# Layer pairs written out, wi and wo of a dense layer in one slab, and three changes of order inside attention and expert layers

**Profile.** The page is one execution under the profiler, slowest core; times in us unless marked ns, Lnnn a source line. Parts: engine busy times, 40 slices in busy tenths (PEclk is TensorE's granted clock), DMA queues, the critical chain, the costliest instruction groups (busy, mean ns, idle before and its releaser), DMA issues.

```text
span 714.7 us, 12482 instructions
## 1 busy us (share of the span) xinstructions
PE 674.9 (94%) x4388; PEld 619.7 (87%) x4388; DVE 500.3 (70%) x1188; ACT 396.9 (56%) x715; POOL 15.6 (2%) x29
## 2 busy tenths in 40 slices
PE   7998999999999899999998999999799989999994
PEld 5998999999999889788887988899798878888894
DVE  6978859678685965588735886377487538864585
ACT  4343654747456365177536666476465547655663
POOL 1000000000000000010000000000000000000000
PEclk9999999999999999999999999999999999999998
DMA  8834345373544714073331433216253404452121
GB/s 306 290 113 177 133 177 215 132 265 113 200 143 166 255 66 188 0 270 118 133 133 41 168 144 133 83 68 219 79 188 125 158 2 140 148 196 83 31 103 45
DMA packets 15644, 102.72 MB, mean 144 GB/s; under 512 B 2548, under 2 KB 2848, under 8 KB 6112
## 3 DMA queue, kind: packets, MB, share of 16 engines
q1 hardware_dynamic: 12400, 91.35, 35.8%
q0 software_dynamic: 1936, 9.86, 3.5%
q10 hardware_dynamic: 1248, 0.74, 0.5%
HBM read 101.13 MB, written 0.81 MB: 143 GB/s over the span
## 4 chain that ended last, share of the span: by engine, by line
issue 66%; PE 25%; DVE 5%; ACT 2%; POOL 1%; DMA 1%; ACTq 0%; DVEq 0%; POOLq 0%
PE bank L1168 6%; PE bank L1170 6%; PE bank L1169 6%; PE bank L1262 3%; PE bank L1305 2%; DVE w_lo L694 1%; DMA iota<-in_iota 1%; POOL rs_out L347 1%; DVE prod L753 1%; DVE elu L855 0%; ACT elu L443 0%; ACT elu L448 0%; PE bank L1246 0%; DVE elu L812 0%; ACT w_hi L392 0%
## 5 line engine op out<-in xcount | busy, mean ns | idle before, releaser
L392 ACT ACTIVATE w_hi<-raw 128x2304 fp32r<-128x2304 f32 (+2 forms) x82 | 161.5, 1990 | 14.4 <-PE bank L1170 13.2
L694 DVE TENSOR_TENSOR w_lo<-raw,w_hi 128x2304 fp32r<-128x2304 f32 (+3 forms) x61 | 142.2, 2333 | 20.6 <-ACT w_hi L392 19.9
L1168 PE MATMUL bank<-act_hi,w_hi 128*128 128x256 f32 (+2 forms) x384 | 115.0, 300 | 7.1 <-DVE act_lo L720 5.0
L1168 PE MATMUL bank<-w_hi,hid_hi 128*128 128x384 f32 (+1 forms) x328 | 112.9, 344 | 2.8 <-DVE hid_lo L1130 2.3
L1168 PE MATMUL bank<-w_hi,act_hi 128*128 128x384 f32 x312 | 108.9, 349 | 3.2 <-ACT h_nat L417 1.4
L1170 PE MATMUL bank<-act_hi,w_lo 128*128 128x256 f32 (+2 forms) x384 | 108.8, 283 | 2.2 <-issue 2.2
L1170 PE MATMUL bank<-w_hi,hid_lo 128*128 128x384 f32 (+1 forms) x328 | 110.0, 335 | 0.0
L1169 PE MATMUL bank<-w_lo,hid_hi 128*128 128x384 f32 (+1 forms) x328 | 109.8, 335 | 0.0
L1169 PE MATMUL bank<-act_lo,w_hi 128*128 128x256 f32 (+2 forms) x384 | 108.6, 283 | 0.0
L1170 PE MATMUL bank<-w_hi,act_lo 128*128 128x384 f32 x312 | 105.1, 337 | 0.0
L1169 PE MATMUL bank<-w_lo,act_hi 128*128 128x384 f32 x312 | 105.1, 337 | 0.0
(11 more groups left out here) (146 smaller groups left out, 938.9 us busy)
## 6 DMA issues: line engine op xcount, KB each, us to landing
raw<-in_slabs SPq DMA_DIRECT2D x74, 1152.0 KB, 5.2
av<-in_avec POOLq DMA_DIRECT2D x8, 768.0 KB, 4.4
bias<-dist_dram POOLq DMA_DIRECT2D x1, 2304.0 KB, 9.9
raw<-in_slabs SPq DMA_DIRECT2D x6, 288.0 KB, 2.9
res<-in_x SPq DMA_DIRECT2D x2, 384.0 KB, 3.6
av<-in_a POOLq DMA_DIRECT2D x1, 768.0 KB, 4.5
out<-v_nat SPq DMA_DIRECT2D x2, 384.0 KB, 2.4
raw<-in_slabs SPq DMA_DIRECT2D x2, 312.0 KB, 3.1
```

What stands on the lines that cost most here:

```text
L392: nc.scalar.activation(w_hi[0:rows, r, 0:n], raw[0:rows, r, 0:n], ACT.Copy)\
L694: nc.vector.tensor_tensor(w_lo[0:rows, r, 0:n], raw[0:rows, r, 0:n], w_hi[0:rows, r, 0:n].bitcast(F32), ALU.subtract)\
L1168: nc.tensor.matmul(to, a_hi, b_hi, start=start, stop=False)
```

**Timings so far.**

| | before |
|---|---|
| median of three runs | 719.83 us (719.34 to 720.0) |
| the profiled execution | 716.37 us, span 714.7 us |
| TensorE busy | 674.9 us (94%) |
| VectorE busy | 500.3 us (70%) |
| ScalarE busy | 396.9 us (56%) |
| granted TensorE clock, mean | 0.992 |

**Task.**

```python
for i in range(4):
    nx = t5_layer_norm(h, ln1[i])            # w * x * rsqrt(mean(x*x) + eps)
    q, k, v = nx @ attn_q[i], nx @ attn_k[i], nx @ attn_v[i]     # 12 heads of 64
    attn = softmax(q k^T + bias)
    h = h + (attn v) @ attn_o[i]
    nx = t5_layer_norm(h, ln2[i])
    y = relu(nx @ ffn_wi[i]) @ ffn_wo[i]     # 96 wide
    if i in (1, 3):
        y = y + moe_ffn(nx, gate_w, w1, w2)  # top 2 of 8 experts, each 96 wide
    h = h + y
return t5_layer_norm(h, ln_f)
```

**Modification.** The loop over layer pairs is written out on the queue of loads, ScalarE, VectorE and TensorE, so that slab numbers and semaphore values are constants. A pair has 23 slabs where it had 24: wo of the dense layer lies behind wi in one slab. The split of the next slab of weights no longer stands between two residual additions. The program of the last layer drops the two slabs, the turning and the splitting for a layer that doesn't follow. `turn_probs(4)` stands before `context(3)`. In a norm `act_high` of a half now stands before the squares of that half's later block, and after attention VectorE takes `act_low` before `rms_start`. Four filling matmuls after the first part of wi are gone, and a wait for the logits stands later.

```diff
-PAIR_SLABS = 24
+PAIR_SLABS = 23
...
             def norm_begin(m, weight):
                 squares(m, 0)
+                act_high(m, 0, weight)
                 squares(m, 1)
-                act_high(m, 0, weight)
                 squares(m, 2)
 
             def norm_end(m, weight, row=None, between=None):
+                act_high(m, 1, weight)
                 squares(m, 3)
-                act_high(m, 1, weight)
...
-            with act.Fori(0, L // 2) as it:
+            for it in range(L // 2):
...
-                    split_pos(it, p0 + 10)
+                    if par == 1:
+                        split_pos(it, p0 + 10)
                     norm_begin(m + 1, ln2(ly))
...
-                        split_pos(it, p0 + 11)
+                        split_pos(it, p0 + 10)
...
-                    split_pos(it, PAIR_SLABS)
-                    split_pos(it, PAIR_SLABS + 1)
-                    norm_begin(m + 2, ln1(ly + 1))
+                    if ly + 1 < L:
+                        split_pos(it, PAIR_SLABS)
+                        split_pos(it, PAIR_SLABS + 1)
+                        norm_begin(m + 2, ln1(ly + 1))
+                    else:
+                        for g in range(3):
+                            squares(m + 2, g)
...
-            with own.loop(0, L // 2, 2 * dense + 11) as it:
+            for it in range(L // 2):
...
-                                (o_part, ly * 2 + 2), (slab_used, pair_slab(it, p0 + 8))],
-                               between=lambda: split_half(it, p0 + 10, 0))
+                                (o_part, ly * 2 + 2), (slab_used, pair_slab(it, p0 + 8))])
+                    act_low(m + 1, 1, ln2(ly))
                     rms_start(m + 1)
-                    act_low(m + 1, 1, ln2(ly))
...
-                        split_half(it, p0 + 10, 1)
                         add_blocks(m + 2, ln1(ly + 1),
...
-                    split_half(it, p0 + 10, 1)
+                    split_pos(it, p0 + 10)
...
-                        if f == 2:
-                            split_pos(it, p0 + 12)
                     expert_low(KC - 1)
-                    split_pos(it, PAIR_SLABS)
+                    split_pos(it, p0 + 12)
+                    if ly + 1 < L:
+                        split_pos(it, PAIR_SLABS)
...
-            with pe.Fori(0, L // 2) as it:
+            for it in range(L // 2):
...
                     value(3)
+                    turn_probs(ly, 4)
                     context(ly, 3)
-                    turn_probs(ly, 4)
...
-                    keep_busy(4)
                     turn_tokens(m + 1, 1)
...
-                            if f == 1:
-                                pe.wait_ge(logitT_ready, it + 1)
...
                             if f == 1:
+                                pe.wait_ge(logitT_ready, it + 1)
...
-                        turn_tokens(m + 2, 0)
+                        if ly + 1 < L:
+                            turn_tokens(m + 2, 0)
```

More of the change, by code:

```diff
@@ L42 @@
 GNN_SLABS = 4 * GH
-PAIR_SLABS = 24
-SLABS = GNN_SLABS + L // 2 * PAIR_SLABS + 2
+PAIR_SLABS = 23
+SLABS = GNN_SLABS + L // 2 * PAIR_SLABS
 REL = 2 * N - 1
@@ L48 @@
 BIG = 3e38
-FIRST_POS = (0, 10)
-WI_POS = (8, 18)
-WO_POS = (9, 23)
+FIRST_POS = (0, 9)
+WI_POS = (8, 17)
+WO_POS = (8, 22)
+WO_AT = (KC * F, 0)
 WI_WIDTH = (F, F + NE)
-W1_POS, W2_POS = 19, 21
-AHEAD = 2
+W1_POS, W2_POS = 18, 20
 LAST_BANKS = (6, 4, 5)
@@ L257, in build @@
         base_lo_ready = sem("base_lo_ready")
+        wi_full = sem("wi_full")
         logitT_ready = sem("logitT_ready")
@@ L278, in slab_shape @@
         def slab_shape(pos):
-            if pos in WI_POS:
-                return P, KC * WI_WIDTH[WI_POS.index(pos)]
-            if pos in WO_POS:
+            if pos == WI_POS[0]:
+                return P, KC * F + D
+            if pos == WI_POS[1]:
+                return P, KC * WI_WIDTH[1]
+            if pos == WO_POS[1]:
                 return F, D
@@ L294, in cols, with slot, pair_round @@
             return slice(half * HALF, (half + 1) * HALF)
-        def pair_round(it, pos):
-            return it * (PAIR_SLABS // RING) + (GNN_SLABS // RING + pos // RING + 1)
         def pair_slab(it, pos):
             return it * PAIR_SLABS + (GNN_SLABS + pos)
+        def slot(it, pos):
+            return pair_slab(it, pos) % RING
+        def pair_round(it, pos):
+            return pair_slab(it, pos) // RING + 1
         block = ctx.enter_context(nc.Block())
@@ L321, in load_pos @@
                 rows, n = slab_shape(pos)
-                r = pos % RING
+                r = slot(it, pos)
                 sp.wait_ge(lo_ready[r], pair_round(it, pos) - 1)
@@ L325, in load_pos @@
                     .then_inc(raw_loaded[r], 16)
[L327 to L330, removed]
+            for it in range(L // 2):
+                for pos in range(PAIR_SLABS):
                     load_pos(it, pos)
@@ L395, in split_pos @@
             def split_pos(it, pos):
-                split(it * (PAIR_SLABS // 4) + (GNN_SLABS // 4 + pos // 4), pos % 4, *slab_shape(pos))
+                split(*divmod(pair_slab(it, pos), RING), *slab_shape(pos))
             def act_high(m, half, weight=None):
@@ L636, in _ @@
                     if par == 0:
-                        act.wait_ge(slab_used, pair_slab(it, WI_POS[0] + 1))
+                        act.wait_ge(wi_full, it + 1)
                         nc.scalar.activation(hid_hi[0:F, KC, :], bank[0][0:F, 0:N], ACT.Relu)\
                             .then_inc(base_hi_ready, 1)
-                        split_pos(it, p0 + 11)
+                        split_pos(it, p0 + 10)
                         norm_begin(m + 2, ln1(ly + 1))
@@ L698, in split_pos @@
             def split_pos(it, pos):
-                split(pair_slab(it, pos), pos % 4, *slab_shape(pos))
+                split(pair_slab(it, pos), slot(it, pos), *slab_shape(pos))
             def split_half(it, pos, half):
-                r, n = pos % 4, SLAB // 2
+                r, n = slot(it, pos), SLAB // 2
                 at = slice(half * n, half * n + n)
-                dve.wait_ge(hi_ready, pair_slab(it, pos + 1))
+                dve.wait_ge(hi_ready, pair_slab(it, pos) + 1)
                 ins = nc.vector.tensor_tensor(w_lo[:, r, at], raw[:, r, at], w_hi[:, r, at].bitcast(F32),
@@ L968, in context_low, with add_blocks @@
                     .then_inc(ctx_lo_ready, 1)
-            def add_blocks(m, weight, announced, scale=False, between=None):
+            def add_blocks(m, weight, announced, scale=False):
                 for g, (full, value) in enumerate(announced):
@@ L981, in add_blocks @@
                     ins.then_inc(res_ready, 1)
-                    if g == (3 if scale else 2):
+                    if g == (3 if scale else 2) and weight is not None:
                         act_low(m, 0, weight)
-                    if g == 2 and between is not None:
-                        between()
             def gate_weights(it, between):
@@ L1018, in _ @@
             act_low(1, 0, ln1(0))
-            dense = 1 + H + 1
-            with own.loop(0, L // 2, 2 * dense + 11) as it:
+            for it in range(L // 2):
                 for par in range(2):
@@ L1145, in _ @@
                             expert_scaled(f + 4)
-                        if f == 2:
-                            split_pos(it, p0 + 12)
                     expert_low(KC - 1)
-                    split_pos(it, PAIR_SLABS)
-                    add_blocks(m + 2, ln1(ly + 1),
+                    split_pos(it, p0 + 12)
+                    if ly + 1 < L:
+                        split_pos(it, PAIR_SLABS)
+                    add_blocks(m + 2, ln1(ly + 1) if ly + 1 < L else None,
                                [(out_part, it * 5 + 4), (slab_used, pair_slab(it, W2_POS + 1)),
@@ L1418, in low_part @@
                     def low_part(pos):
-                        pe.wait_ge(lo_ready[pos % RING], pair_round(it, pos))
+                        pe.wait_ge(lo_ready[slot(it, pos)], pair_round(it, pos))
                     low = lambda m_: lambda k: pe.wait_ge(act_lo_ready, m_ * KC + (k + 1))
@@ L1425, in _ @@
                     low_part(p0)
-                    r = p0 % RING
+                    r = slot(it, p0)
                     by_features(bank[0][:, 0:N], r, 0, P, ready=low(m), chunks=early)
@@ L1443, in feature @@
                             low_part(pos)
-                        last = by_features(bank[FEATURE_BANK[n]][:, 0:N], pos % RING, c * P, (c + 1) * P)
+                        last = by_features(bank[FEATURE_BANK[n]][:, 0:N], slot(it, pos), c * P, (c + 1) * P)
                         last.then_inc(slab_used if c == 2 else qk_part, 1)
@@ L1452, in value @@
                             low_part(pos)
-                        last = by_tokens(g, pos % RING, act_hi, act_lo, bank[VALUE_BANK[g]][:, 0:HALF])
+                        last = by_tokens(g, slot(it, pos), act_hi, act_lo, bank[VALUE_BANK[g]][:, 0:HALF])
```

(33 more changed lines are left out.)

**Predicted.** TensorE was taken to bound the layers, with only its few gaps to win or lose. 3.7 + 5.2 + 1.8 - 3.2 - 1.6 = 5.9 us took 719.8 to 714.0 us, range 708.5 to 718.3.

**Outcome.** Faster: a run takes 2.6% less time than it did.

The kernel after takes 700.18 us (median of four runs, 699.65 to 700.92), the kernel before 719.66 us in the same comparison. The ratio is 0.9744, with a 95% interval of 0.9719 to 0.9769. By the ratio that is 18.4 us less (the two medians lie 19.5 us apart), three times the gain that was forecast, and outside the forecast range.

A forecast was written before the change was run, and what follows sets the result against it.

The forecast's parts named there:

- the list of gaps: TensorE hardly stops inside attention, so only its few gaps, at the turn of the loop and the norms, can change.
- the turn of the loop: Between layer pairs: two TensorE stops that no engine explains, 1.5 and 2.2 us, vanish in straight code; 3.7 us won.
- `turn_probs(4)`: In attention, ahead of `context(3)`: covers the 2.0 us wait for v, but the turned probabilities' copy has less time; counted nothing.
- losses: New norm order: 0.8 us at each start of attention, about 0.4 us after it, four layers; 3.2 and 1.6 us lost.
- the residual addition: After attention, last block: no half split ahead and ScalarE free earlier for the high part; 1.3 us in four layers, 5.2 us.
- the rest of the dense layers and the last turning: Half split ahead of the dense layer's additions and useless turning in the last layer: together worth about 1.8 us.
- The way to the other side: Written-out code stops all along the layers, say seven times 1.5 us; costs 10 us, ends at 724 us; chance of slower 0.07.

**Why the prediction was wrong.**

The direction was right, the size was not: a gain of 5.9 us was forecast, and the comparison gives 18.4 us (18.1 us in the layers of the traces). TensorE bounds the layers, and its gaps were the right place to look.

**The step that failed** is the list of gaps. The forecast looked for them at the turn of the loop and at the norms only. Of the 12.2 us between it and the traces, 8.1 us stand in three places to which it gave no term of their own: 3.2 us at the first part of wi, 2.9 us among the experts, and 2.0 us at `turn_probs(4)`. Another 2.4 us are losses put too large (4.8 us forecast, 2.4 us found between the two traces), and 2.0 us are the turn of the loop (3.7 us forecast, 5.7 us found). The two terms that are left were near: 5.1 us for 5.2 us at the residual addition, and 1.5 us for 1.8 us in the rest of the dense layers and the last turning.

**The main cause.** The largest part of the gain is that splits of weights no longer stand, on VectorE and ScalarE, ahead of short operations that TensorE waits for. In the traces it is 10.1 us of 18.1: 5.1 us at the residual addition after attention (where four filling matmuls that covered the wait went with the split), 2.9 us among the experts, 2.1 us at the high parts after attention in the dense layers. The first two were put back one at a time in the kernel after: with half a split between the residual additions again it took 707.56 us instead of 700.18 (6.8 us more in the trace), and with the split among the experts again 703.49 us (2.9 us more in the trace). The third is read from the traces: ScalarE began the high parts 1.68 us after TensorE began to turn their half, and 0.42 us after it without the split; with the old order of squares and high parts put back, the dense layers kept this gain, so the order doesn't make it. No run put that split back alone. The second part is the turn of the loop, 5.7 us in the traces: the kernel before with only its loops written out took 715.27 us instead of 719.32.

**The residual addition was right in size.** 1.3 us in each of four layers, 5.2 us, was forecast, and 5.1 us was found. That it fits so well is in part luck, as the forecast counted the earlier high parts in, and they came on top. The gain needs both edits, the split gone and the four filling matmuls gone: with no wait to cover these cost 0.9 us a layer (with them alone put back the kernel took 704.37 us, 3.5 us more in the trace). The forecast said that they only covered the wait. They seem to have done more: with the split back and without them, the clock in the dense layers fell to a mean of 0.83 over 10 us and cost another 1.0 us in each, where the kernel before, with both, kept 1.00.

**The turn of the loop was put too small.** It was sized by TensorE's two stops, 3.7 us. The trace loses 5.7 us there, because TensorE ran on at half the clock for some 3 us after the second stop. And the forecast took the stops for TensorE's alone. With only TensorE's loop written out the kernel took 718.26 us, hardly less than before: ScalarE stood still for 5.89 us at its own turn of the loop and then loaded a table for 1.28 us, VectorE waited for it and TensorE for VectorE. All four loops together bring the gain; the share of one can't be read from its own stops.

**The split among the experts was missed.** The forecast doesn't speak of it, though the diff moves it. The split ran for 2.55 us between the low parts of the third and the fourth block, and TensorE waited 1.16 us for the latter in each of two layers, 1.43 us with what follows it. The list of TensorE's waits had it (2.3 us in two waits for the experts' low part), and the diff moved the line that stood ahead of that part: the two were not brought together.

**The first part of wi was put inside another term.** The earlier high parts were counted in the 1.3 us of the residual addition. They are a gain of their own, 3.2 us: 1.06 us in each dense layer, where a split by ScalarE went elsewhere, and 0.53 us in each expert layer, where they go ahead of a block of squares.

**`turn_probs(4)` was put at nothing and is worth 2.0 us.** The forecast feared that ScalarE's split would delay the copy of the turned probabilities; no wait for that copy appears after, and the wait for v, 2.7 us in the four layers before, is gone in all of them. This is read from the traces; no run put the old order back.

**The losses were put at 4.8 us and are about half of that.** With the old order at the norms put back, the layers were only 1.6 us shorter: 2.6 us of losses gone, and 1.0 us lost again at the first part of wi in the expert layers. The mechanism is there: at the start of attention in the last layer VectorE's low parts began 2.5 us after the start of the turning, where it had been 1.1 us. That is 1.4 us later and not two. They then ran back to back, as their high parts had been done, and TensorE had 2.2 us of other work after the turning, not 1.2, in both kernels. It loses 0.4 us at each start of attention, not 0.8; after attention it loses 0.5 us in each expert layer and nothing in the dense ones, where 0.4 us in every layer was forecast. In time the two orders can't be told apart (699.48 and 700.18 us, in separate comparisons).

**The way to the other side**, stops for instructions all along the straight code, doesn't show: the waits of TensorE from 370 us on add up to 3.4 us, none of them without a named releaser.

What stays open: the kernel before with its loops written out gains 4.0 us (2.5 to 5.5) in time and 5.7 us in the trace. Only one execution of each was traced, and the code ahead of the layers varies by one to three microseconds between them, so the difference has no cause that is shown.

**What to carry to other kernels.**

Where one engine bounds a kernel and others prepare its operands, look for each wait of that engine, however short, and read what the releasing engine did just before: a long operation without hurry in front of a short one that is waited for is the first thing to move. Such gains add up over the layers, and each has to be looked for in the diff, line by line. A loop that several engines run is a loop on each of them: look at what all of them do at its turn before it is called cheap, and don't expect the whole gain from writing it out on one.

**What the runs showed of the hardware.**

- At the turn of this loop TensorE made two stops (1.53 and 2.22 us) and ScalarE stood 5.59 us, all without a releaser, with nine packets of instructions in the same 8 us. With TensorE's loop alone written out its two stops were gone, and seven packets were left. ScalarE loaded a table anew at the turn (1.28 us), which the written-out code did not.
- Packets of instructions did not stop TensorE by themselves: 32 came in between 300 and 690 us of the written-out kernel, and none of its waits there was without a releaser.
- Short waits of TensorE cost more than their length in the dense layers of one run: after waits of 0.96, 0.65 and 0.20 us the granted clock fell (a mean of 0.83 over 10 us). Without the first of them (waits of 0.65 and 0.21 us, in the kernel after), or with one wait of 1.13 us in an expert layer, it stayed at 1.00.
